# Expert tiles of a mixture-of-experts layer: both turns of a tile moved from TensorE to transposing DMAs

## The edit

The splits now work on unturned rows: ScalarE and VectorE read the gathered f32 rows, and `h`, from SBUF, and write both f16 halves side by side. SyncE's queue then turns each pair of halves with one transposing DMA: 128 x 1024 f16 for the rows and 128 x 768 for the inner rows, each into one of two buffers. TensorE only multiplies, in the order up(t), down(t - 2). Gathers have four buffers and run six ahead; a buffer is free once its split is done. The chain of adds is as before.

```diff
-        XG = 3
+        XG = 4
...
+            def turn_x(t):
+                sp.wait_ge(s["x_lo_s"], t + 1)
+                if t >= 2:
+                    sp.wait_ge(s["up"], t - 1)
+                sp.dma_start_transpose(xT[:, t % 2, :, :], x_parts[:, t % 2, :]).then_inc(xT_s[t % 2], 16)
+
+            def turn_h(t):
+                sp.wait_ge(s["h_lo_s"], t + 1)
+                if t >= 2:
+                    sp.wait_ge(s["down"], t - 1)
+                sp.dma_start_transpose(hT[t % 2], h_parts[:, t % 2, :]).then_inc(hT_s[t % 2], 16)
+
+            turn_x(0)
+            turn_x(1)
+            for t in range(NT):
+                if t + 2 < NT:
+                    turn_x(t + 2)
+                turn_h(t)
...
@@ GpSimd
+                    g.wait_ge(s["x_lo_s"], t + AHEAD - XG + 1)
+
+                    g.wait_ge(gathered[(j + XG - 1) % XG], (i + (j + XG - 1) // XG + 1) * 16)
 
                     g.wait_ge(added[(j - 1) % XG], (i + (1 if j else 0)) * 16)
...
@@ VectorE
+            def low_x(t, j):
                 v.wait_ge(s["x_hi_s"], t + 1)
+                v.tensor_tensor(x_parts[:, j % 2, D:2 * D], xg[:, j, :], x_parts[:, j % 2, 0:D],
+                                ALU.subtract).then_inc(s["x_lo_s"], 1)
+
+            def tile(t, j, ahead=True):
                 v.wait_ge(s["gate_s_s"], t + 1)
+                wait(v, "h_lo_s", t)
+                v.scalar_tensor_tensor(out=h, in0=pH[1][:, 0:H], scalar=1.0 / WSCALE, in1=gate_s,
                                        op0=ALU.mult, op1=ALU.mult).then_inc(s["h_ready"], 1)
+                if ahead:
+                    low_x(t + 3, (j + 3) % XG)
                 v.wait_ge(s["h_hi_s"], t + 1)
+                v.tensor_tensor(h_parts[:, j % 2, HP:HP + H], h, h_parts[:, j % 2, 0:H], ALU.subtract).then_inc(s["h_lo_s"], 1)
...
@@ ScalarE
+            def high_x(t, j, count, free):
+                act.wait_ge(gathered[j], count)
+                if free is not None:
+                    act.wait_ge(xT_s[j % 2], free)
+                act.activation(x_parts[:, j % 2, 0:D], xg[:, j, :], ACT.Copy).then_inc(s["x_hi_s"], 1)
...
+            with act.Fori(2, turns) as i:
+                for j in range(XG):
                     t = i * XG + j
                     gate(t)
+                    high_h(t, j, (i * 2 + j // 2) * 16)
+                    high_x(t + 3, (j + 3) % XG, (i + (j + 3) // XG + 1) * 16, (i * 2 + (j + 3) // 2) * 16)
+                    weigh(t - LAG, (j - LAG) % XG, (i - (1 if j < LAG else 0)) * 16)
...
@@ TensorE
-            turn_x(1, 1, 16)
-            turn_h(0)
-            turns = NT // XG - 1
-            with pe.Fori(0, turns) as i:
-                for j in range(1, XG + 1):
-                    t = i * XG + j
-                    up(t, expert(t))
-                    turn_x(t + 1, (j + 1) % XG, (i + (j + 1) // XG + 1) * 16)
-                    down(t - 1, expert(t - 1))
-                    turn_h(t)
...
+            up(1, expert(1), 1, 16)
+            turns = (NT - LAG) // 2
+            with pe.Fori(1, turns + 1) as i:
+                for j in range(2):
+                    t = i * 2 + j
+                    up(t, expert(t), j, (i + 1) * 16)
+                    down(t - LAG, expert(t - LAG), j, i * 16)
```

More of the change, by code:

```diff
@@ L167, in build_program @@
             "p (j t) -> p j t", t=NT)
-        XG = 3
+        XG = 4
         xg = xn[:, 0:XG, :]
         y_out = x_in[:, 0:XG, :]
[L174 to L179, removed]
+        x_parts = first_space[:, 0:2 * D].bitcast(F16).rearrange("p (a n) -> p a n", a=2)
+        xT = first_space[:, 2 * D:4 * D].bitcast(F16).rearrange("p (a k m) -> p a k m", a=2, m=P)
+        h_parts = first_space[:, 4 * D:4 * D + 2 * HP].bitcast(F16).rearrange("p (a n) -> p a n", a=2)
+        turned = [wqT[:, :, :].rearrange("p k d -> p (k d)").bitcast(F16)[:, KD * D - 2 * HP:KD * D],
+                  a_flat[:, D:D + HP].bitcast(F16)]
+        hT = [m.rearrange("p (k m) -> p k m", m=P) for m in turned]
+        gate_s = a_flat[:, 0:H]
+        h = csc_bc[:, 0:H]
         AHEAD = XG + 2
+        LAG = 2
         turn_ix = sb("turn_ix", [P, XG, 2], U32)
@@ L203, in build_program @@
             rt exp_s used_s prefix table idx_s te_s table_free
-            h_pad_s ix_s gather0 gather1 gather2 pXt x_hi_s x_lo_s up gate_s_s h_ready pTt h_hi_s h_lo_s down y_ready add0 add1 add2 init_s"""
+            h_pad_s ix_s gather0 gather1 gather2 gather3 x_hi_s x_lo_s xT0 xT1 up gate_s_s h_ready h_hi_s h_lo_s hT0 hT1 down y_ready add0 add1 add2 add3 init_s"""
         s = {k: sem(k) for k in names.split()}
@@ L207, in build_program @@
         wl_late = [s["wl0_late"], s["wl1_late"]]
-        gathered = [s["gather0"], s["gather1"], s["gather2"]]
-        added = [s["add0"], s["add1"], s["add2"]]
+        gathered = [s["gather0"], s["gather1"], s["gather2"], s["gather3"]]
+        added = [s["add0"], s["add1"], s["add2"], s["add3"]]
+        xT_s = [s["xT0"], s["xT1"]]
+        hT_s = [s["hT0"], s["hT1"]]
         def wait(eng, name, count):
@@ L462, in _ @@
                 if t >= XG:
-                    g.wait_ge(s["pXt"], t - XG + 1)
+                    g.wait_ge(s["x_lo_s"], t - XG + 1)
                 gather(t % XG, gather_id[:, t:t + 1])
@@ L473, in _ @@
                     g.wait_ge(s["y_ready"], t + 1)
-                    g.wait_ge(gathered[j], (i + 2) * 16)
+                    g.wait_ge(s["x_lo_s"], t + AHEAD - XG + 1)
+                    g.wait_ge(gathered[(j + XG - 1) % XG], (i + (j + XG - 1) // XG + 1) * 16)
                     g.wait_ge(added[(j - 1) % XG], (i + (1 if j else 0)) * 16)
@@ L755, in _ @@
             second_scores(b)
-            v.wait_ge(s["cscbc_s"], B)
-            v.memset(h[:, H:HP], 0.0).then_inc(s["h_pad_s"], 1)
             v.wait_ge(s["consts_a"], N_CONST)
@@ L843, in _ @@
                                    in1=piece(w_hi, E - 1, 1), op0=ALU.mult, op1=ALU.subtract).then_inc(s["wlo_s"], 1)
-            def low_x(t):
+            def low_x(t, j):
                 v.wait_ge(s["x_hi_s"], t + 1)
-                v.tensor_tensor(x_lo[:, :, :].rearrange("p k m -> p (k m)"), pA[0][:, :],
-                                x_hi[:, :, :].rearrange("p k m -> p (k m)"), ALU.subtract).then_inc(s["x_lo_s"], 1)
-            def tile(t, more=True):
+                v.tensor_tensor(x_parts[:, j % 2, D:2 * D], xg[:, j, :], x_parts[:, j % 2, 0:D],
+                                ALU.subtract).then_inc(s["x_lo_s"], 1)
+            def tile(t, j, ahead=True):
                 v.wait_ge(s["gate_s_s"], t + 1)
-                wait(v, "pTt", t)
-                v.scalar_tensor_tensor(out=h[:, 0:H], in0=pH[1][:, 0:H], scalar=1.0 / WSCALE, in1=gate_s[:, :],
+                wait(v, "h_lo_s", t)
+                v.scalar_tensor_tensor(out=h, in0=pH[1][:, 0:H], scalar=1.0 / WSCALE, in1=gate_s,
                                        op0=ALU.mult, op1=ALU.mult).then_inc(s["h_ready"], 1)
-                if more:
-                    low_x(t + 1)
+                if ahead:
+                    low_x(t + 3, (j + 3) % XG)
                 v.wait_ge(s["h_hi_s"], t + 1)
-                v.tensor_tensor(h_lo[:, :, :].rearrange("p k m -> p (k m)"), pB[0][:, 0:HP],
-                                h_hi[:, :, :].rearrange("p k m -> p (k m)"), ALU.subtract).then_inc(s["h_lo_s"], 1)
-            low_x(0)
+                v.tensor_tensor(h_parts[:, j % 2, HP:HP + H], h, h_parts[:, j % 2, 0:H], ALU.subtract).then_inc(s["h_lo_s"], 1)
             v.wait_ge(s["wlo_g"], low_count(E - 2, 1))
+            h_halves = h_parts.rearrange("p a (v n) -> p (a v) n", v=2)
+            v.memset(h_halves[:, :, H:HP], 0.0).then_inc(s["h_pad_s"], 1)
+            for t in range(3):
+                low_x(t, t)
             for n_v, src in enumerate((p_hi[:, :, :], prob_lo)):
@@ L868, in _ @@
             last.then_inc(s["table_free"], 1)
-            tile(0)
+            tile(0, 0)
             v.wait_ge(s["table"], 2)
@@ L875, in _ @@
             v.tensor_scalar(slot_w, slot_w, gates_t[:, 1:2], 1.0 / WSCALE, ALU.mult, ALU.mult).then_inc(s["idx_s"], 1)
-            with v.Fori(1, NT - 1) as t:
-                tile(t)
-            tile(NT - 1, more=False)
+            for t in range(1, XG):
+                tile(t, t)
+            turns = (NT - 3) // XG
+            with v.Fori(1, turns) as i:
+                for j in range(XG):
+                    tile(i * XG + j, j)
+            for t in range(turns * XG, NT):
+                tile(t, t % XG, ahead=t + 3 < NT)
         @block.scalar
@@ L1042, in _ @@
             scale(E - 1, 0)
-            def high_x(t):
-                act.wait_ge(s["pXt"], t + 1)
-                act.activation(x_hi[:, :, :].rearrange("p k m -> p (k m)"), pA[0][:, :], ACT.Copy).then_inc(s["x_hi_s"], 1)
+            def high_x(t, j, count, free):
[3 more added lines that the diff above has]
+                act.activation(x_parts[:, j % 2, 0:D], xg[:, j, :], ACT.Copy).then_inc(s["x_hi_s"], 1)
             def gate(t):
```

(71 more changed lines are left out.)

## The computation

```python
def _L0_ffn_ref(x, Wg, W1, W2, W3):      # x: [4, 512, 512], W1/W2: [8, 352, 512], W3: [8, 512, 352]
    scores = jnp.einsum('btd,ed->bte', x, Wg)
    topk_s, topk_i = jax.lax.top_k(scores, TOP_K)          # TOP_K = 2
    probs = jax.nn.softmax(topk_s, axis=-1)
    ...
    for e in range(E):
        h = jax.nn.silu(jnp.einsum('btd,hd->bth', x, W1[e])) * jnp.einsum('btd,hd->bth', x, W2[e])
        y = y + w[..., e:e + 1] * jnp.einsum('bth,dh->btd', h, W3[e])
    return y
x = x + jnp.tanh(g_xattn[0]) * _L0_xattn_ref(_layernorm(x, axis=-1), fside_BxS2xS2_0, ctx_1024)
x = x + jnp.tanh(g_ffn[0]) * _L0_ffn_ref(_layernorm(x, axis=-1), L0_ffn_Wg, L0_ffn_W1, L0_ffn_W2, L0_ffn_W3)
```

## Where the time went without the edit

| | |
|---|---|
| median of three runs | 548.99 us (548.7 to 549.0) |
| the profiled execution, span | 547.1 us |
| TensorE matmuls busy over the span | 389.4 us (71%), 2313 instructions |
| TensorE busy, 310 to 400 us | 90.00 of 90.00 us, granted clock 1.00 |
| ScalarE / VectorE busy, 310 to 400 us | 30.05 / 25.79 us |
| share of the DMA engines, 310 to 400 us | 0.48 |
| time on the chain that ended last | PE 55%, DVE 23% |

### Profiler output for the unedited kernel

How to read it: one execution, slowest core, us unless ns; L and a number is a source line. 1 busy time by engine, 2 the same in 40 slices (tenths; PEclk the granted TensorE clock), 3 DMA queues, 4 the chain that set the end, 5 groups by cost and what they waited for, 6 DMA issues and landing times.

```text
span 547.1 us, 8061 instructions
## 1 busy us (share of the span) xinstructions
PE 389.4 (71%) x2313; PEld 257.8 (47%) x2314; DVE 314.9 (58%) x517; ACT 204.2 (37%) x311; POOL 241.9 (44%) x225
## 2 busy tenths in 40 slices
PE   1356366557565747550039999999999999999991
PEld 1244344444354424340026666666666666666650
DVE  4797999998999877878972322322222322222320
ACT  0333358235714580744412333333333333333330
POOL 2411745583658455216430444444454444444322
PEclk9998768786865685765559999999999999999996
DMA  6917314671473147681020444554444454444533
GB/s 253 424 52 290 115 39 154 193 316 38 153 218 137 40 153 266 260 294 83 0 78 19 78 77 77 87 91 89 78 77 80 85 93 87 77 77 83 89 40 38
DMA packets 19309, 68.08 MB, mean 124 GB/s; under 512 B 2464, under 2 KB 2464, under 8 KB 16224
## 3 DMA queue, kind: packets, MB, share of 16 engines
q0 software_dynamic: 8736, 20.45, 21.1%
q1 hardware_dynamic: 6864, 40.13, 19.8%
q10 hardware_dynamic: 3696, 7.34, 3.6%
HBM read 49.04 MB, written 18.87 MB: 124 GB/s over the span
## 4 chain that ended last, share of the span: by engine, by line
PE 55%; DVE 23%; issue 9%; POOL 6%; ACT 3%; DMA 2%; POOLq 0%; DVEq 0%; ACTq 0%
PE pH L1313 26%; PE pY L1330 13%; PE pA L1300 3%; PE pA L1092 3%; DVE a L593 2%; PE pB L1321 2%; POOL w_hi L370 2%; POOL w_hi L396 2%; PE pB L1092 2%; DVE x_in L819 2%; PE pY L1209 2%; DVE s_col L617 1%; DVE a L782 1%; DVE first_space L581 1%; POOL w_lo L375 1%
## 5 line engine op out<-in xcount | busy, mean ns | idle before, releaser
L1313 PE MATMUL pH<-w_hi,first_space 128*128 x624 | 148.1, 316 | 2.7 <-DVE first_space L848 2.7
L1313 PE MATMUL pH<-w_lo,first_space 128*128 x312 | 98.6, 316 | 0.0
L854 DVE SCALAR_TENSOR_TENSOR csc_bc<-pH,first_space 128x352 f32<-128x352 f32 x39 | 20.4, 524 | 106.1 <-ACT first_space L1052 106.1
L1313 PEld LDWEIGHTS pH<-w_hi,first_space 128*128 128x128 f16 x624 | 61.6, 99 | 34.8 <-issue 3.4
L1330 PE MATMUL pY<-w_hi,first_space 128*128 x234 | 76.0, 379 | 1.5 <-DVE first_space L859 1.5
L859 DVE TENSOR_TENSOR first_space<-pB,first_space 128x384 f16<-128x384 f32 x39 | 21.7, 557 | 70.0 <-ACT first_space L1056 70.0
L454 POOL DMA_INDIRECT rows<-x_in,turn_ix x33 | 52.5, 1591 | 17.9 <-issue 17.9
L1052 ACT ACTIVATE first_space<-pH 128x352 f32<-128x352 f32 x39 | 18.1, 463 | 112.2 <-PE pH L1313 112.2
L1092 PE MATMUL pA<-ident,xn 128*128 128x128 f32 x128 | 28.0, 394 | 32.9 <-DVE xn L558 19.2
L1062 ACT ACTIVATE x_in<-pY,y_tmp 128x512 f32<-128x512 f32 x39 | 26.8, 687 | 58.5 <-PE pY L1330 58.5
L458 POOL COPY turn_ix<-y_tmp 128x2 uint32 (+1 forms) x34 | 6.2, 184 | 92.6 <-ACT x_in L1062 65.4
(11 more groups left out here) (195 smaller groups left out, 741.4 us busy)
## 6 DMA issues: line engine op xcount, KB each, us to landing
w_stage<-wexp SPq DMA_DIRECT2D x7, 1408.0 KB, 6.7
w_stage<-wexp SPq DMA_DIRECT2D x7, 768.0 KB, 6.4
x_in<-x_t SPq DMA_DIRECT2D x4, 1024.0 KB, 6.9
w_hi<-w_turned SPq DMA_DIRECT2D x4, 1024.0 KB, 8.4
w_hi<-w_t SPq DMA_DIRECT2D x4, 1024.0 KB, 6.0
w_hi<-x_t SPq DMA_DIRECT2D x4, 1024.0 KB, 6.8
rows<-w_hi ACTq DMA_DIRECT2D x4, 1024.0 KB, 4.5
xn_rows<-w_lo ACTq DMA_DIRECT2D x3, 1024.0 KB, 8.7
```

The source lines that it names most:

```text
L1313: last = pe.matmul(pH[part][:, 0:H], xs[:, k, :], weights(ws, e, lo, lo + H), start=(k == 0 and m == 0), stop=(k == KD - 1 and m == 2))
```

## Expected

The prediction took serial adds, each waiting for the one before to land, as the bound: 6.12 us plus 0.3 us for the transposes, 6.42 us a tile, 244 us, 5 us more than before; 553 us, range 532 to 600.

## On the chip

Change in run time: +20.1%.

The changed kernel takes 657.11 us (655.14 to 658.99) against 548.85 us of the kernel before, a ratio of 1.2008 (95% interval 1.1959 to 1.2057): 20% slower. The profiled execution spans 654.9 us, the one before 547.1 us.

The account below looks back on a forecast made before the run.

Parts of the forecast that it names:

- chain of adds: Adds into the output, each waiting until the one before has landed; claimed to hold the tile, left as it is by the change.
- something else does: Step claiming that serial adds into the output, 6.12 us each, hold a tile above the 5.54 us left on TensorE.
- TensorE's 5.54 us: Tile time left on TensorE for its two products, 3.58 and 1.96 us, once both turns are taken off it.
- 6.12 us a turn: Time from one add's start to the next, 415.30 to 421.42 us, read from one turn of the kernel before.
- 6.42 us a tile: Forecast tile time in the stage of tiles 1 to 38: 6.12 us between adds plus 0.3 us on each landing.
- lag of two tiles: Leaves each transpose over 7 us until wanted, so its latency was to cost little, only at the stage's start and end.
- the prediction's sum: Stage of tiles 1 to 38 at 6.42 us each, 244 us, 5 us more than before.
- 2.5 us of the 16 DMA engines a tile: Added DMA time for transposing 256 KB of rows and 192 KB of inner rows, at the rate of gathers and adds.
- The 0.3 us put on each add's landing: Lengthening of each add's landing by the transposes on the DMA engines, 0.3 us a tile.
- The gain was bounded as forecast: Bound on the stage's gain: 28 us over 38 tiles by TensorE alone, 6 us at best by the serial adds.
- the 28 us that leave TensorE: Both turns taken off TensorE: 0.74 us a tile, 28 us over 38 tiles, if nothing else holds a tile above 5.54 us.

## Looking back

### Why the prediction was wrong

The direction, slower, was right; the size was not: 553 us with a range of 532 to 600 was forecast, 657.11 us was measured.

**The main cause is a closed loop of waits that the prediction did not see.** Before, GpSimd issued the gather of tile t + 5 behind the add of output t, and output t was weighed on ScalarE in the turn of tile t + 1: three turns before the gathered rows were wanted. In the changed kernel the second product (`down`) runs two tiles behind, so output t is weighed in the turn of tile t + 2, and GpSimd issues the gather of tile t + 6 behind its add; but the rows are now split three tiles ahead, so ScalarE wants tile t + 6 in the turn of tile t + 3, and it wants it before it weighs output t + 1. One gather must land before the next can be issued. A tile then takes 9.4 us, of which 4.6 to 5.4 us (5.1 us by the median) is one gather's landing; ScalarE waited 192.2 us for gathers from 330 to 640 us. The fourth buffer and the gather number six gave no lead, because the issue hung on the weighed output and not on a free buffer.

What shows it: with only GpSimd's order changed (the gather issued before it waits for the tile's weighed output, so one output earlier), which takes the loop off the chain of waits, the kernel took 1.0044 times the kernel before, about 550 us (555 us by the median of all ten executions); the loop is worth 107 of the 108 us by which the changed kernel is slower. With only the order on ScalarE and VectorE changed (the output weighed before the rows of three tiles ahead are split) it took 564.28 us: there one gather's landing still has to be waited for in every two tiles, 13.2 us from gather to gather on the chain of waits. With the loop kept and the transposes replaced by plain DMAs of 64 bytes a partition (the later tiles then multiply stale rows) it still took 626.7 us. With ScalarE's order changed and the transposes replaced it took 535.48 us, so without the transposes the loop is worth 91 us.

**The step that failed** is "something else does": the prediction looked for what would hold the tile above TensorE's 5.54 us, found the chain of adds (each waits for the landing of the one before, 6.12 us a turn) and took it for the only one, 6.42 us a tile with the transposes beside it. The loop of gather, split and weighing holds a tile for 9.4 us instead. The prediction said that the lag of two tiles costs little because each transpose has over 7 us until it is wanted. That counts the lag's room for the transposes alone; the same lag put off the output that releases the gather. The code shows it before any run: in GpSimd's queue the gather is issued behind the wait for `y_ready`, the weighed output, and in ScalarE's queue `high_x(t + 3, ...)`, which waits for the gather, stands ahead of `weigh(t - LAG, ...)`, which raises `y_ready`.

**With the loop off the chain, the rest of the forecast comes close, in part by luck.** The kernel that gathers first took about 550 us where 553 us was forecast, and adds that follow one another by landing are its chain, as forecast. The 6.12 us a turn came from one turn with a long landing: the copy of indices began 5.39 us after the add did, where the kernel before has adds that land in 4.7 to 5.1 us from 340 to 500 us, 4.8 us by the median. With ScalarE's order changed and the transposes replaced the adds turn in 5.82 us (the mean of 24 turns from 336 to 475 us). With the transposes and GpSimd gathering first they turn in 6.17 us (27 turns from 334 to 501 us), not 6.42 us. So the base was 0.3 us too high and the transposes' part, 0.35 us, a little above the 0.3 us forecast. By the tiles alone that kernel would be 4 us faster than the kernel before (38 x 0.1 us); its profiled execution is 4 us longer (551.1 against 547.1 us), so some 8 us, an estimate, lie outside the steady tiles, which the prediction's sum had at nothing.

**The transposes were priced nearly right.** The forecast was 2.5 us of the 16 DMA engines a tile, at the rate of the gathers and adds. Measured: 2.7 us a tile in the changed kernel and 3.0 us with ScalarE's order changed, beside 3.3 us for the gathers and adds (2.9 us before). Together that is 6.3 of 6.6 us a tile, so the DMA engines are 96% busy there. With GpSimd gathering first they are 98% busy and a tile takes 6.2 us, so 96% were not yet the limit; whether 98% are, or the serial adds alone, no run separates. The same 16 engines take both streams, 45.5% and 50.8% of their time with ScalarE's order changed. This agrees with the Trainium skill, "DMA: Bandwidth & Descriptors", section "Issuing engines are not separate DMA queues", by which DMAs started from SyncE and from GpSimd run on the same 16 engines and interleave. The queue of SyncE is no limit: a transposing DMA holds it for 1.21 to 1.26 us, two of them 2.5 us a tile.

**The 0.3 us put on each add's landing** was too small in the changed kernel (5.9 us against 4.8 us; that this comes of a tile's work arriving in bursts is argued, not shown) and about right without the closed loop (5.0 us by the median with either order changed, with single landings of up to 7.8 us). In the time of the kernel the transposes cost 14 us with the loop off the chain (20 us by the median of all ten executions), near the 11 us (38 x 0.3 us) of the forecast; where the chain waits for gathers they cost 29 to 31 us.

**The gain was bounded as forecast.** TensorE does its two products in about 5.5 us a tile: the last two first products of the changed kernel, with no gather left, are 5.52 us apart (ScalarE begins to work on their results at 625.85 and 631.37 us). But with ScalarE's order changed and the transposes replaced the kernel took 535.48 us, a gain of 12 us at 5.8 us a tile, because the adds follow one another by landing. Of the 28 us that leave TensorE, that is all that any run gained, and the transposes' 14 us take it back.

TensorE's clock is lower in the changed kernel, 0.86 granted from 340 to 500 us against 1.00, and over the whole execution its second product's matmuls take 465 to 474 ns on average against 379 ns. The engine waits by up to 4.0 us before each of these products, and no step of the loop is a matmul, so this is a consequence and not the cause: with GpSimd's order alone changed the granted clock of the same stretch is 0.99.

### What to carry to other kernels

When a product is moved further behind and its inputs are prepared further ahead, recount for every prefetch in how many turns of the slowest queue its issue comes before its first use; a buffer count or an index "t + 6" says nothing if the issue waits for an output. Check each in-order engine for a wait on a DMA that stands ahead of the instruction which, over other engines, releases the next issue of that DMA. Moving that wait back by one instruction can leave a loop over two tiles (here 564 us); issuing the DMA one output earlier took it off the chain (550 us). Work taken off a full engine pays only down to the next chain (here serial adds at 5.8 us a tile), and what it becomes elsewhere (here 448 KB a tile on engines already 47% busy) has to fit beside what is there.

### What the runs showed of the hardware

- A transposing DMA of 128 x 1024 or 128 x 768 f16 from SBUF to SBUF ran, by the busy time of the 16 engines beside the other traffic, at about 153 GB/s with the DMA engines 96% busy (11.14 MB in 45.5% of 160 us), 171 GB/s in the changed kernel (7.91 MB in 28.9% of 160 us), in packets of under 512 bytes (about 250 bytes on average). The gathers and adds of 2 KB rows beside it ran at 157 GB/s (12.79 MB in 50.8% of 160 us). The Trainium skill, "Advanced Engine Details and Errata", section "X-Bar Transpose (TRN2)", expects 350 to 400 GB/s; the measurement differs and decides here.
- Landing of the 256 KB transpose: 5.4 us by the median in the changed kernel, issued beside a gather, an add and the other transpose; a transposing DMA holds SyncE's queue for 1.2 to 1.3 us. With the DMA engines 96% and 98% busy the median was 5.7 and 4.3 us.
- With the DMA engines 98% busy ten executions of one kernel spread from 548.7 to 564.6 us; those of the kernel before stayed between 545.7 and 549.0 us, and four with the DMA engines 96% busy between 562.1 and 566.7 us. What spreads them is not shown.
